# Chunks of edges grouped by four and by two in the adjacency build of a four-layer graph network

**Profiler page.** The page is one execution under the profiler, slowest core; times in us unless marked ns, Lnnn a source line. Parts: engine busy times, 40 slices in busy tenths (PEclk is TensorE's granted clock), DMA queues, the critical chain, the costliest instruction groups (busy, mean ns, idle before and its releaser), DMA issues.

```text
span 1612.1 us, 23726 instructions
## 1 busy us (share of the span) xinstructions
PE 1356.2 (84%) x6097; PEld 757.2 (47%) x6097; DVE 1060.5 (66%) x3431; ACT 573.5 (36%) x914; POOL 73.5 (5%) x64
## 2 busy tenths in 40 slices
PE   1576767777888697979969999998999999859797
PEld 1111111114665475756645555554555555447575
DVE  7788888884545434243458888885887888753423
ACT  6665666653222501001033444334433444330100
POOL 4000000000111100000020000000000000020000
PEclk9999999999999898999979999999999999969899
DMA  2000000003344000001063333433133332570020
GB/s 50 1 0 0 0 0 0 0 0 132 118 160 194 19 0 0 0 0 41 0 134 55 74 68 79 81 75 81 27 79 84 65 74 60 228 282 0 0 58 23
DMA packets 196910, 94.48 MB, mean 59 GB/s; under 512 B 165847, under 2 KB 190454, under 8 KB 196854
## 3 DMA queue, kind: packets, MB, share of 16 engines
q1 hardware_dynamic: 196854, 93.82, 21.5%
HBM read 27.49 MB, written 25.36 MB: 33 GB/s over the span
## 4 chain that ended last, share of the span: by engine, by line
PE 73%; DVE 10%; ACT 7%; issue 4%; DVEq 4%; DMA 0%; SPq 0%; POOL 0%; ACTq 0%; POOLq 0%
PE psum L760 25%; PE psum L921 17%; PE psum L911 17%; PE psum L716 7%; ACT arena L568 5%; DVEq L1114 3%; DVE arena L1096 2%; PE psum L849 2%; PE psum L778 1%; PE psum L892 1%; PE psum L790 1%; PE psum L784 1%; DVE arena L1221 1%; DVE arena L1219 1%; ACT arena L615 1%
## 5 line engine op out<-in xcount | busy, mean ns | idle before, releaser
L760 PE MATMUL psum<-adjacency,arena 128*128 (+1 forms) x3000 | 438.9, 305 | 44.2 <-issue 15.0
L760 PEld LDWEIGHTS psum<-adjacency,arena 128*128 128x128 f16 x3000 | 294.5, 100 | 178.1 <-issue 50.2
L716 PE MATMUL psum<-arena 125*128 125x500 f16 x400 | 229.1, 606 | 110.5 <-DVE arena L1096 103.9
L911 PE MATMUL psum<-arena 128*128 (+1 forms) x800 | 319.6, 501 | 1.6 <-ACT arena L667 1.6
L921 PE MATMUL psum<-adjacency,arena 128*128 128x400 f32 x800 | 315.5, 503 | 3.4 <-DVE adjacency L1393 3.4
L568 ACT ACTIVATE arena<-psum 128x1000 f16<-128x1000 f32 x200 | 200.5, 1003 | 122.6 <-PE psum L716 122.6
L1393 DVE CUSTOM_DVE_ANT_0 adjacency<-adjacency 128x400 f32<-128x400 f32 x400 | 225.2, 572 | 16.7 <-ACT adjacency L682 6.9
L1386 DVE CUSTOM_DVE_ANT_0 adjacency<-adjacency,psum 128x400 f32<-128x400 f16 x400 | 225.8, 567 | 7.2 <-PE psum L911 4.5
L682 ACT ACTIVATE adjacency<-adjacency,arena 128x400 f32<-128x400 f32 x400 | 209.4, 614 | 46.5 <-DVE arena L1410 46.5
L921 PEld LDWEIGHTS psum<-adjacency,arena 128*128 128x128 f32 x800 | 152.1, 191 | 123.1 <-issue 6.8
L911 PEld LDWEIGHTS psum<-arena 128*128 128x128 f32 x800 | 147.5, 189 | 111.6 <-issue 3.9
(11 more groups left out here) (157 smaller groups left out, 799.1 us busy)
## 6 DMA issues: line engine op xcount, KB each, us to landing
adjacency_by_src<-adjacency SPq DMA_DIRECT2D x5, 4000.0 KB, 12.7
adjacency<-adjacency_by_src SPq DMA_DIRECT2D x2, 8000.0 KB, 23.1
x_after_l<-arena SPq DMA_DIRECT2D x10, 320.0 KB, 5.0
arena<-x_after_l SPq DMA_DIRECT2D x10, 320.0 KB, 4.7
arena<-in_x SPq DMA_DIRECT2D x8, 320.0 KB
adjacency<-adjacency_by_src SPq DMA_DIRECT2D x1, 2400.0 KB, 10.5
adjacency<-adjacency_by_src SPq DMA_TRANSPOSE x80, 4.3
out<-arena SPq DMA_DIRECT2D x4, 320.0 KB
```

The source lines that it names most:

```text
L716: pe.matmul(psum[:, k % BANKS, 0:KEYS], hot_slo[:, k % HOTS // GROUP, :, k % GROUP], hot_key[:, k % HOTS, :], start=True, stop=True).then_ ...
L760: last = pe.matmul(psum[:, bank, 0:HALF], parts[:, k, tt, :], A[:, tt, ds(c * BW + h * HALF, HALF)], start=start, stop=stop)
L911: pe.matmul(psum[:, j % SBANKS, 0:SW], HT[:, j * P:(j + 1) * P], HT[:, ds(c * SW, SW)], start=True, stop=True).then_inc(s_s, 1)
```

**Timings so far.**

| | before |
|---|---|
| median of three runs | 1614.1 us (1612.74 to 1618.21) |
| profiled execution, its own time | 1613.92 us |
| span of the trace | 1612.1 us |
| PE busy, whole span | 1356.2 us (84%) |
| DVE busy, whole span | 1060.5 us (66%) |
| ACT busy, whole span | 573.5 us (36%) |
| L716, products of the build, x400 | 229.1 us busy, mean 606 ns |
| L568, copies of two banks, x200 | 200.5 us busy, mean 1003 ns |
| L1125, additions, x400 | 167.7 us busy, mean 419 ns |
| L1096, keys, x404 | 139.3 us busy, mean 345 ns |
| L1091, places for four chunks, x101 | 42.5 us busy, mean 420 ns |

**Computes.**

```python
edge_index = jnp.stack([src, dst])
h = jnp.maximum(_layernorm(x, axis=-1), 0.0)
x = x + _L0_gnn_ref(h, edge_index, ...)
h = jnp.maximum(_layernorm(x, axis=-1), 0.0)
x = x + _L1_gnn_ref(h, edge_index, ...)
h = jnp.maximum(_layernorm(x, axis=-1), 0.0)
x = x + _L2_gnn_ref(h, edge_index, ...)
h = jnp.maximum(_layernorm(x, axis=-1), 0.0)
x = x + _L3_gnn_ref(h, edge_index, ...)
```

**Patch.** The first 96 chunks are taken in units of four, the next 104 in units of two, the last 200 alone: 276 units. All chunks of a unit take their keys relative to the least of their first destinations, their products accumulate in one PSUM bank, and one copy (of one bank) and one addition follow for each unit. The chunks' order over the partitions is interleaved so that the four chunks of a row follow one another. The loops over 40 chunks are written out; the arrays have 12 buffers in place of 8 and are made six chunks ahead; the copies go to five buffers in place of eight, and first destinations are read for 20 units at a time.

```diff
-TURN = 40
 LOADED = 20
 PAIR = 4096
 BANKS = 8
+COUNTS = 5
+QUAD_ROWS = 24
+PAIR_ROWS = 50
...
-HOTS = 8
+HOTS = 12
+WIDE_HOTS = 8
...
-AHEAD = 4
+AHEAD = 6
+UNITS = tuple((k, 4) for k in range(0, GROUPS * QUAD_ROWS, 4)) + \
+    tuple((k, 2) for k in range(GROUPS * QUAD_ROWS, GROUPS * PAIR_ROWS, 2)) + \
+    tuple((k, 1) for k in range(GROUPS * PAIR_ROWS, CHUNKS))
+UNIT_OF = {k + j: u for u, (k, m) in enumerate(UNITS) for j in range(m)}
...
     def dst_view(a):
-        return a.rearrange("o (g c j) -> c (o g) j", g=GROUPS, c=GC)
+        return a.rearrange("o (c g j) -> c (o g) j", g=GROUPS, c=GC)
...
-        with act.Fori(0, CHUNKS // TURN) as i:
-            for k in range(0, TURN, 2):
-                b = k % BANKS
-                act.wait_ge(s_out, i * TURN + TURN + k + 2)
-
-                act.wait_ge(s_acc, i * TURN + TURN + k + 2 - BANKS)
-                act.activation(counts[:, b:b + 2, :], psum[:, b:b + 2, 0:KEYS], ACT.Copy).then_inc(s_cnt, 1)
+        for u, (k, m) in enumerate(UNITS):
+            act.wait_ge(s_out, k + m)
+            if u >= COUNTS:
+                act.wait_ge(s_acc, u - COUNTS + 1)
+            act.activation(counts[:, u % COUNTS, :], psum[:, u % BANKS, 0:KEYS], ACT.Copy).then_inc(s_cnt, 1)
...
-        pe.sem_inc(s_out, TURN)
-        with pe.Fori(0, CHUNKS // TURN) as i:
-            for k in range(TURN):
-                pe.wait_ge(s_hk, i * TURN + k + 1)
-                if k % 2 == 0:
-
-                    pe.wait_ge(s_cnt, i * (TURN // 2) + k // 2 + 1)
-                pe.matmul(psum[:, k % BANKS, 0:KEYS], hot_slo[:, k % HOTS // GROUP, :, k % GROUP], hot_key[:, k % HOTS, :],
-                          start=True, stop=True).then_inc(s_out, 1)
+        for k in range(CHUNKS):
+            u = UNIT_OF[k]
+            first, m = UNITS[u]
+            pe.wait_ge(s_hk, k + 1)
+            if k == first and u >= BANKS:
+                pe.wait_ge(s_cnt, u - BANKS + 1)
+            pe.matmul(psum[:, u % BANKS, 0:KEYS], hot_slo[:, k % HOTS // GROUP, :, k % GROUP], hot_key[:, k % HOTS, :],
+                      start=(k == first), stop=(k == first + m - 1)).then_inc(s_out, 1)
...
         link(dve.tensor_reduce(base, dst_f, AX.X, ALU.min))
+        by_pair = base[0:PAIR_ROWS].rearrange("p (n k) -> p n k", k=2)
+        link(dve.tensor_reduce(least_of_2[0:PAIR_ROWS], by_pair, AX.X, ALU.min))
+        link(dve.tensor_copy(by_pair, least_of_2[0:PAIR_ROWS].unsqueeze(2).broadcast_to([PAIR_ROWS, 2, 2])))
+        link(dve.tensor_reduce(least_of_4[0:QUAD_ROWS], least_of_2[0:QUAD_ROWS], AX.X, ALU.min))
+        link(dve.tensor_copy(base[0:QUAD_ROWS], least_of_4[0:QUAD_ROWS].broadcast_to([QUAD_ROWS, GROUPS])))
...
+        def hot(k):
 
             b = k % HOTS
+            if k % GROUP == 0 and k >= HOTS:
+
+                dve.wait_ge(s_out, k + GROUP - HOTS)
+            elif k >= HOTS:
+                dve.wait_ge(s_out, k + 1 - HOTS)
             if k % GROUP == 0:
...
+                hot_places(b, k)
+            hot_keys(b, k).then_inc(s_hk, 1)
+
+        def first_destinations(u):
+
+            words = nc.values_load_multi_w_load_instructions(
+                base_pair[:, u // 2:min(u + LOADED, len(UNITS)) // 2], engines=[mybir.EngineType.DVE], min_val=0,
+                max_val=N * PAIR, skip_runtime_bounds_check_because="two destinations, each a node: 0 to N - 1")[1]
+            return [nc.s_assert_within(lo, 0, N - 1, skip_runtime_bounds_check_because="a node: 0 to N - 1")
+                    for word in words for lo in (word & (PAIR - 1), word >> 12)]
+
+        def add(u, lo):
+            dve.wait_ge(s_cnt, u + 1)
+            if u:
+                dve.wait_ge(s_acc, u)
+            win = A[:, :, ds(lo, WIN)]
+            dve.tensor_tensor(win, win, counts[:, u % COUNTS, :].rearrange("p (t w) -> p t w", w=WIN),
+                              ALU.add).then_inc(s_acc, 1)
 
         for k in range(AHEAD):
...
+            hot(k)
+        for k in range(CHUNKS):
+            u = UNIT_OF[k]
+            first, m = UNITS[u]
+            if k == first and u % LOADED == 0:
+                lows = first_destinations(u)
+            if k + AHEAD < CHUNKS:
+                hot(k + AHEAD)
+            if k == first + m - 1:
+                add(u, lows[u % LOADED])
```

More of the change, by code:

```diff
@@ L41 @@
 ACT_ZEROS = 11
-PREPARED = 14
+PREPARED = 18
 WIDE_STEPS = 4
-AHEAD = 4
+AHEAD = 6
[3 more added lines that the diff above has]
+UNIT_OF = {k + j: u for u, (k, m) in enumerate(UNITS) for j in range(m)}
 BLOCKS = 5
@@ L211, in build @@
     shiT = take(CHUNKS)[0:EC]
-    base_pair = take(CHUNKS // 2, I32)[0:1]
-    base_odd = take(CHUNKS // 2)[0:1]
+    base_pair = take(len(UNITS) // 2, I32)[0:1]
+    base_odd = take(len(UNITS) // 2)[0:1]
     widest = take(2)[0:1, 0:1]
@@ L216, in build @@
     hot_key = take(HOTS * KEYS, FP16)[0:EC].rearrange("p (b n) -> p b n", b=HOTS)
-    counts = take(BANKS * KEYS, FP16).rearrange("p (b n) -> p b n", b=BANKS)
+    counts = take(COUNTS * KEYS, FP16).rearrange("p (b n) -> p b n", b=COUNTS)
     iota_each_i = counts[0:EC, 2:5, :].rearrange("p b n -> p (b n)").bitcast(I32)[:, 0:GROUP * P]
@@ L222, in build @@
     stats = take(TILES * 6).rearrange("p (t s) -> p t s", t=TILES)
-    out_of = take(2 * CHUNKS)[0:EC].rearrange("p (s k) -> p s k", s=2)
+    out_of = hot_key[:, WIDE_HOTS:, :].rearrange("p b n -> p (b n)").bitcast(F32)[:, 0:2 * CHUNKS]\
+        .rearrange("p (s k) -> p s k", s=2)
     hot_slo = take(HOTS * P, FP16)[0:EC].rearrange("p (g n c) -> p g n c", g=HOTS // GROUP, c=GROUP)
@@ L243, in build @@
     base, base_ii = edge_array(GROUPS), edge_array(GROUPS, I32)
+    least_of_2, least_of_4 = edge_array(2), edge_array(1)
     span = edge_array(2)[:, 0:1]
@@ L264, in build @@
     s_base = sem("bases_in_sbuf")
-    BUILT = TURN + CHUNKS + 1
+    BUILT = len(UNITS) + 1
     s_x = sem("x_loaded")
@@ L347, in build, with of_group @@
     s_back = [sem(f"adjacency_{w}_reloaded") for w in ("first_tiles", "next_tiles", "last_tiles")]
+    def of_group(row, g):
+        return row.rearrange("p (c g) -> p c g", g=GROUPS)[:, :, g]
     def dst_view(a):
-        return a.rearrange("o (g c j) -> c (o g) j", g=GROUPS, c=GC)
+        return a.rearrange("o (c g j) -> c (o g) j", g=GROUPS, c=GC)
     block = ctx.enter_context(nc.Block())
@@ L702, in _ @@
             for b, v in enumerate((key, slo, dst_f, shi)):
-                pe.transpose(psum[0:EC, b, g * GC:(g + 1) * GC], v[:, g, :], ident[0:GC, 0:GC])
-            pe.transpose(psum[0:1, 4, g * GC:(g + 1) * GC], base[:, g:g + 1], ident[0:GC, 0:GC])
+                pe.transpose(of_group(psum[0:EC, b, 0:CHUNKS], g), v[:, g, :], ident[0:GC, 0:GC])
+            pe.transpose(of_group(psum[0:1, 4, 0:CHUNKS], g), base[:, g:g + 1], ident[0:GC, 0:GC])
         pe.transpose(psum[0:1, 4, CHUNKS:CHUNKS + GC], span, ident[0:GC, 0:GC]).then_inc(s_keyT, 1)
         pe.wait_ge(s_keysb, 7)
-        pe.sem_inc(s_out, TURN)
-        with pe.Fori(0, CHUNKS // TURN) as i:
-            for k in range(TURN):
-                pe.wait_ge(s_hk, i * TURN + k + 1)
-                if k % 2 == 0:
-                    pe.wait_ge(s_cnt, i * (TURN // 2) + k // 2 + 1)
-                pe.matmul(psum[:, k % BANKS, 0:KEYS], hot_slo[:, k % HOTS // GROUP, :, k % GROUP], hot_key[:, k % HOTS, :],
-                          start=True, stop=True).then_inc(s_out, 1)
+        for k in range(CHUNKS):
[6 more added lines that the diff above has]
+                      start=(k == first), stop=(k == first + m - 1)).then_inc(s_out, 1)
         pe.wait_ge(s_keysb, 7)
@@ L725, in wide_products @@
                 def wide_products(n, first=False, last=False):
-                    pe.wait_ge(s_whot, r * (CHUNKS // HOTS) + n + 1)
-                    for k in range(HOTS):
+                    pe.wait_ge(s_whot, r * (CHUNKS // WIDE_HOTS) + n + 1)
+                    for k in range(WIDE_HOTS):
                         done = pe.matmul(psum[:, 0, 0:KEYS], hot_slo[:, k // GROUP, :, k % GROUP], hot_key[:, k, :],
-                                         start=(first and k == 0), stop=(last and k == HOTS - 1))
+                                         start=(first and k == 0), stop=(last and k == WIDE_HOTS - 1))
                     done.then_inc(s_wout, 1)
@@ L734, in _ @@
                 wide_products(0, first=True)
-                with pe.Fori(1, CHUNKS // HOTS - 1) as n:
+                with pe.Fori(1, CHUNKS // WIDE_HOTS - 1) as n:
                     wide_products(n)
-                wide_products(CHUNKS // HOTS - 1, last=True)
+                wide_products(CHUNKS // WIDE_HOTS - 1, last=True)
         def aggregate(p, c, after=None, reloaded=False):
@@ L1025, in _ @@
         for s, v in ((s_aggT, 2), (s_x1, 16), (s_o, 1), (s_y, 1), (s_u, 1), (s_g, 1), (s_gel, 1),
-                     (s_ot, 2), (s_p, 2 * TILES), (s_z, SBANKS), (s_pv, 2 * TILES), (s_cnt, BANKS // 2),
+                     (s_ot, 2), (s_p, 2 * TILES), (s_z, SBANKS), (s_pv, 2 * TILES),
```

(35 more changed lines are left out.)

**Outcome.** Faster: a run takes 3.6% less time than it did.

| | before | after |
|---|---|---|
| median of three runs | 1614.1 us (1612.74 to 1618.21) | 1555.3 us (1555.21 to 1560.96) |
| span of the trace | 1612.1 us | 1553.4 us |
| first addition of the build begins | 46.18 us | 46.53 us |
| last addition ends | 369.45 us | 310.66 us |

The ratio is 0.9642 with a 95% interval of 0.9599 to 0.9684: 58.8 us less, by the medians. From the first addition to the last the build took 323.3 us before and 264.1 us after, 59.2 us less. So the whole of the difference lies in the build, and what follows only comes earlier.

A forecast was written before the change was run, and what follows sets the result against it. VectorE, its instructions following without a gap, was taken to bound the adjacency build. Savings of 41 (additions) + 14 (waits) + 3 - 1 (small terms) = 57 us gave 1557 us, range 1545 to 1576.

The forecast's parts named there:

- The additions: In the adjacency build on VectorE: 124 of 400 additions go, at 0.33 us each, saving 41 us.
- the waits for first destinations: VectorE's stops in the build to read first destinations: 19 of 45.7 us become 13 of 31 us, 14 us less.
- the small terms: Around the build: no chunks beyond the end (1.4 us), longer lead (1.5 us), together 3; four steps before keys cost 1.
- 0.33 us for each addition: On VectorE in the build: an addition takes 0.33 us from start to start, all of it on the path.
- Single chunks unchanged: Build, 200 single chunks: places, keys and products stay as they are, a group of four chunks taking 2.76 us.
- TensorE keeps up: Groups of four: about 0.42 us a product against VectorE's 0.43 a chunk; falling behind at 0.6 gives back some 25 us.
- Straight-line code that stalls: Written-out build loop: 2.7 us stall per ten of 400 chunks adds 108 us, about 1665 us; slower overall 0.04.

**Why the prediction was right, and which of its terms were mis-sized.**

The prediction was 1557 us, 57 us faster; measured were 1555.3 us and 58.8 us. The mechanism held: VectorE sets the pace of the build, and what it no longer does comes off the time. The terms held less well. The additions gave 44 us where 41 were forecast, the waits for first destinations 23 us where 14 were, the small terms about nothing where 2 were, and a loss of about 9.5 us among the single chunks was put at nothing. That the total came within 2 us is luck: these errors cancel.

- **The main cause is the grouping.** It removes 124 of 400 additions from VectorE, the engine that sets the pace of the build, and with them a third of the waits in which VectorE reads first destinations. Two kernels that differ in nothing but the grouping show it: all chunks single took 1622.3 us and grouped 1555.3 us; with the two waits of each addition swapped in both, 1603.9 us and 1546.2 us. So grouping is worth 58 to 67 us. With the waits swapped the traces account for the 58: the rounds are 44 us shorter, and the waits for first destinations take 22.5 us in place of 36.8. The rival, that the gain comes from writing the loop out, the longer lead and the other buffers, falls: those alone left the time 0.5% above the kernel before, and 0.6% below it with the waits swapped.

- **0.33 us for each addition: right as the price of one that stays, low for those that go.** Four chunks under one addition were forecast at 1.70 us, and the trace after has 1.70 us from place to place; for two groups of two it has 2.03 us, 0.33 us more. But the saving was put at 124 x 0.33 = 41 us, and the rounds give 24 x (2.76 - 1.70) + 26 x (2.76 - 2.03) = 44 us, 0.35 to 0.37 us for each addition removed. The round before, 2.76 us, was longer than its own steps, 0.33 + 4 x 0.26 + 4 x 0.33 = 2.69 us, in part because about one addition in four started 0.30 us or more behind its key and not 0.26. With groups of two in place of those of four (24 additions more) the kernel took 1567.2 us, 11.9 us more, of which 24 x 0.33 = 8 us are additions and 2 us are waits for destinations.

- **Single chunks unchanged: wrong by about 9 us.** The sum took it that places, keys and additions of the 200 single chunks would go on at 2.76 us for four. They took 2.95 us, 50 x 0.19 = 9.5 us more. In the loop of the kernel before, 300 of the 400 additions have a register step on the line of the second wait, and only 100 a wait as an instruction of its own there:

```profile
L1123 DVEq EVENT_SEMAPHORE  x100: 21/21/21, 38.9 to 366.7; - x100
L1123 DVEq ALU_OP  x300: 40/45/45, 46.5 to 368.6; - x150
```

  Written out with constants, 275 of the 276 additions have such a wait apart, and it is the one for the addition before. Only when that addition has ended is it passed, and the wait for the copy still stands behind it, with the address steps. Swapping the two waits, one line, brought the round back to 2.75 us and the time to 1546.2 us, 9.1 us less; the address steps stand behind in both orders. The rival, that ScalarE's 276 copies into five buffers set this pace, falls with it, since the swap changes nothing there.

- **Waits for first destinations: 23 us less, not 14.** Their number, 13, was right; their length was taken from the loop at 2.4 us each, and they took 22.7 us in all: 0.9 us among groups of four, 1.4 us among groups of two and up to 1.9 us among single chunks. Written out but without groups, 19 of them took 36.8 us in place of 45.7; the groups bring the rest. The read itself did not become faster. Its median is 2.28 us before, after, and written out without groups (least, median and most in ns, first and last start in us):

```profile
L1114 DVEq TENSOR_LOAD <-arena x20: 2282/2284/2541, 35.8 to 353.1; - x20
L1131 DVEq TENSOR_LOAD <-arena x14: 1846/2284/2533, 36.4 to 297.4; - x14
L1126 DVEq TENSOR_LOAD <-arena x20: 2279/2283/2531, 35.6 to 342.9; - x20
```

  What differs is how much work VectorE still has in hand when a read begins. Before, every second read began with nothing left in hand, as the one at 108.7 us, when the last addition had ended at 108.62. After, reads began at 145.7 us among single chunks, 102.4 among groups of two and 77.8 among groups of four, and VectorE worked on until 146.10, 103.36 and 79.28: 0.4, 0.9 and 1.4 us of the read were hidden.

- **TensorE keeps up: right, with more room than forecast.** In the groups of four it was put at 0.42 us a product, just below VectorE's 0.43. The trace shows pairs of products in 0.66 us, two of them in each round of 1.70 us, with idle time in which TensorE waits for VectorE's keys:

```profile
82.31 0.66 PE L726 MATMUL psum<-arena 125*128 125x500 f16 x2 [0.19 <-DVE arena L1115]
83.17 0.66 PE L726 MATMUL psum<-arena 125*128 125x500 f16 x2 [0.19 <-DVE arena L1115]
```

  The granted clock was 1.00 (2.4 GHz) over the groups of four, 0.84 on average over those of two and 0.50 (1.2 GHz) over the single chunks.

- **Straight-line code that stalls, at 1665 us: it did not come.** In the trace after, VectorE's waits of the class "issue" in the build are those for destinations and 1.1 us besides.

- **The small terms: about nothing, not 2 us.** Forecast were 3 us for the arrays no longer made beyond the end and for the longer lead, less 1 us for the four small steps. The first key began at 36.42 us in place of 35.76 (35.66 without groups, so that the steps cost about 0.8 us), and the first addition came at 46.53 us, 0.35 us later than before, with ten chunks' arrays made ahead of it in place of five. The arrays beyond the end are gone (400 keys in place of 404), but at the end each addition waits for the one before: the last six took 3.39 us from the first start to the last, and 3.35 us before, with keys and a set of places between them.

The gain thus falls apart in three steps, each measured: the written-out loop with the waits in a good order 1614.3 to 1603.9 us, the grouping to 1546.2 us, and the order of the waits that the change has, back up to 1555.3 us.

The overlap on which the sum rests agrees with a page: the Trainium skill, "VectorE: DVE Perf Modes", section "The DRAIN you can't avoid", says that an instruction that isn't held back starts before the one ahead has drained; here a key of 0.35 us lets the next instruction start after 0.26 us. The same section reports eight copies that took the same time with a semaphore after each as with one after the last alone. In this kernel a wait on the semaphore of the instruction before does cost time: with only additions left, each began 0.18 to 0.28 us after the end of the one before, and the order of the waits alone moved it by 0.07 us.

**What to carry to other kernels.**

Price a saving on the bounding engine by the distance of starts (0.33 us an addition, and 0.35 to 0.37 measured), not by the duration in the table (0.42 us), and only there; check first that the distances add up to the round. When a loop is written out, look again at every dependence of an instruction on the one before on its own engine: put the wait that comes last behind the other waits, because a wait left behind it is paid each time (0.07 us here, 0.19 us in a round of four chunks, 9 us in all). Moving the address steps ahead of it as well was not tried. A right total can hide several wrong terms; add up the rounds of the trace after, stage by stage, before calling it understood.

**What the runs showed of the hardware.**

One wait more behind a late one costs VectorE about 0.07 us where only additions follow one another (0.25 us idle against 0.18 us). The Trainium skill, "Advanced Engine Details and Errata", section "Network/Comms", gives 50 to 100 ns for a sequencer to read a semaphore's value; the measured step lies in that range, but no run shows that it is such a read.

A read of ten words from SBUF into VectorE's registers took 2.28 us (the median) in every kernel here. The idle time that it cost once the additions had begun, 0.9 to 2.7 us, depended on the work that VectorE still had in hand at its start.

TensorE's granted clock and its products did not go together among single chunks. In a long stretch of the build the two kernels without groups show the following rows (stretch and its length in us; busy us and number of PE, PEld, DVE, ACT and POOL; granted clock; DMA share; GB/s), first with the waits as in the change, then swapped:

```profile
46.50:370.00 323.50, 233.21 (x388) 43.83 (x388) 285.23 (x872) 227.99 (x390) 0.00 (x0) 0.50 0.00 1
```

```profile
46.50:350.00 303.50, 231.31 (x386) 43.69 (x386) 266.68 (x868) 226.90 (x388) 0.00 (x0) 1.00 0.00 1
```

The granted clock is 0.50 (1.2 GHz) in one and 1.00 (2.4 GHz) in the other, and yet a product took 607 and 608 ns on average. Nothing in this stage hung on it. The kernel without groups and with the waits as in the change was timed eight times: in four executions the mean granted clock was 0.86 and the time 1621.8 to 1622.3 us, in the other four 0.96 to 0.97 and 1622.1 to 1626.5 us. And with the waits swapped in the grouped kernel, the single chunks ran at 2.75 us per four at a granted clock of 0.50, as fast as before the change at 1.00. Which clock the products really ran at stays open.
